# Tapered teams in ascending degree, and x gathered between rounds, in a graph network kernel

## The chip, the core and the metric

The kernel runs on one core of a Trainium2 chip. The metric is the device time of one launch in microseconds (us): the median of three runs, of kernels whose inputs and outputs are the same.

## The reference, cut to what matters

A graph has 6250 nodes and 50,000 random edges, taken both ways, with one loop on each node. `src` and `dst` list 106,250 directed edges. Two networks run one after the other, each with a residual and a layer norm.

```python
x = layernorm(x + moe(x, edges)); x = layernorm(x + gat(x, edges))

def moe(x):                                   # IN 128, H 256, 3 rounds
    h = x @ W_in + b_in
    for l in range(3):
        agg = segment_sum(h[src], dst) / deg
        logits = concat([h, agg]) @ router_W[l] + router_b[l]      # 8 experts
        gates = softmax of the two largest logits, else 0
        weak = relu(agg @ weak_W[l] + weak_b[l])                   # 4 experts, 256 -> 256
        strong = relu(agg @ W1[l] + b1[l]) @ W2[l] + b2[l]         # 4 experts, 256 -> 512 -> 256
        h = h + sigmoid(h @ conf_W[l] + conf_b[l]) * sum(gates * experts)
    return h @ W_out + b_out                                       # 256 -> 128
def gat(x): two attention layers over the same edges, 4 heads of 32, then 1 head of 128
```

## The kernel before

The nodes are sorted by degree and cut into 49 groups of 128, one node to a partition. A group needs as many *slots* as its largest node has neighbours, at least 8: 798 slots in all by the reference's degrees, padded to 800. One slot is one gather by POOL of 128 rows out of a table in memory (L591). The slots land in `ring`, 32 slots in units of four; a body of the gather loop is one turn of the ring. DVE sums a group's slots (`aggregate`), and each unit that it has read raises `ring_free`; ahead of slot 2 of a unit POOL waits until that unit's earlier content has been read. So POOL can be up to 30 slots ahead of DVE. SP waits for the landed gathers and tells DVE (`tell`), copies the lists of row numbers, and loads each round's weights. There are five such passes over the 800 slots: three rounds of the MoE network (`hidden_tab`), two attention layers (`gat_tab`).

A round first makes the *own states* on PE (L1633, L1644): each group's state is turned and multiplied by its half of the router. Then it goes team by team, a team being four groups (12 teams of four and one of one). In `step`, PE turns the aggregated rows (L1655), makes the router product (L1665) and turns it back (L1672, `turn_logits`), and makes the four weak (L1691, L1693) and four strong experts (L1681, L1704, L1706) for all groups of the team. ACT moves products out of PSUM with relu and gates. DVE in the same step aggregates the *next* team, one group in each quarter of the step (`gather_next`), ranks this team's experts (`rank_experts`, `weigh_experts`), and adds the experts' results to `h_res` (`add_strong` L925, `add_weak` L934). So DVE is one team ahead of PE, and POOL up to 30 slots ahead of DVE. After the last group `fill_up` frees the padding slots. ACT stores each finished team into the next round's table. POOL's next round waits for all these stores (`table_done`), since any row may be asked for.

The table of each round is in the order of the groups. Which rank by degree stands at which position is set by `rank_i` in the preparation: position times 12 modulo 49, so that the round goes four times from light to heavy groups (8 to 34, 10 to 25, 10 to 23, 9 to 22 slots).

In round 2 the step also projects the finished team to 128 columns (`turn_state`, `project`: L1724, L1726). DVE adds x to it and takes the layer norm's sums (`residual` L990, `variances` L1002, `normalize` L1009); twelve of the 13 residuals lie in the last two steps. The rows of x are gathered by POOL (49 gathers, L628) into the ring's memory once round 2's slots are read.

## Time and profile before

| | us |
|---|---|
| median of 3 runs (5828.79 to 5833.21) | 5830.27 |
| the profiled execution, its own time | 5846.44 |
| its span | 5844.8 |
| preparation, to the start of round 0 | 296.5 |
| round 0, round 1 | 1120.6, 1108.8 |
| round 2 with the passage to the attention layers | 1183.2 |
| the two attention layers and the end | 2135.7 |

Over the span PE is busy 55%, DVE 58%, ACT 21%, POOL 71%. PE has hardly any work in the attention layers; its share is near full in the rounds. A busy share says little here, since the stages differ: the windows by round and stage are read first, and then single instructions of a step, of the head and of the tail of a round.

### The profile page before, as it was taken

How to read it: one execution, taken by the hardware profiler on the slowest of the kernel's cores; microseconds unless marked ns; L12 is line 12 of the kernel's file. 1: busy time of each engine (PE TensorE's matmuls, PEld its weight loads, DVE VectorE, ACT ScalarE, POOL GpSimd, SP SyncE). 2: the span in 40 equal slices, each digit the busy share in tenths (PEclk: the TensorE clock that was granted, in tenths of full speed). 3: DMA queues.
4: the chain of work that ended last, by engine and by line, in shares of the span. 5: the costliest groups of instructions: out<-in, count | busy, mean ns of one | idle time of the engine just before them, and what ended most of it. 6: DMA issues, size and time to landing. Idle time of an engine off the chain costs nothing.

```text
span 5844.8 us, 59667 instructions
## 1 busy us (share of the span) xinstructions
PE 3228.9 (55%) x11995; PEld 2036.3 (35%) x11995; DVE 3414.8 (58%) x6741; ACT 1202.4 (21%) x2737; POOL 4173.8 (71%) x4323
## 2 busy tenths in 40 slices
PE   4088899999879899989899999200000000000000
PEld 3064555557545555565565566200000000000000
DVE  3246766773656676536566665555565556566563
ACT  1022323333223233323333333200000000000000
POOL 7777777772777777557777776477777767777777
PEclk8579999998889999979999999655555555555555
DMA  4244444441443333233333332222222222222221
GB/s 110 79 137 107 112 113 109 109 109 50 143 108 111 107 111 108 81 113 104 101 103 99 103 96 65 56 59 59 59 59 59 59 46 55 55 56 56 55 55 50
DMA packets 249575, 500.72 MB, mean 86 GB/s; under 512 B 104203, under 2 KB 133444, under 8 KB 249050
## 3 DMA queue, kind: packets, MB, share of 16 engines
q0 software_dynamic: 176592, 446.04, 29.2%
q1 hardware_dynamic: 56234, 33.56, 2.2%
q10 hardware_dynamic: 16608, 19.67, 0.9%
q14 instruction: 105, 0.86, 0.1%
q8 instruction: 36, 0.59, 0.0%
HBM read 464.21 MB, written 34.76 MB: 85 GB/s over the span
## 4 chain that ended last, share of the span: by engine, by line
POOL 26%; PE 22%; issue 16%; DVE 13%; DVEq 12%; DMA 5%; ACT 2%; ACTq 0%; POOLq 0%; SPq 0%
POOL ring L591 23%; PE ps_w1a L1681 4%; PE ps_w1b L1681 4%; PE ps_gate L1706 3%; DMA ring<-gat_tab,stage 3%; PE ps_wide L1706 3%; DVE ps_wide L1139 3%; PE ps_weak_a L1693 2%; PE ps_weak_b L1693 2%; DMA ring<-hidden_tab,stage 2%; DVEq L887 2%; DVE ps_wide L934 2%; DVEq L1171 1%; DVEq L1181 1%; DVEq L1184 1%
## 5 line engine op out<-in xcount | busy, mean ns | idle before, releaser
L591 POOL DMA_INDIRECT ring<-hidden_tab,stage x2400 | 2320.5, 967 | 950.5 <-issue 889.9
L591 POOL DMA_INDIRECT ring<-gat_tab,stage x1600 | 1542.3, 964 | 590.6 <-issue 547.9
L890 DVE TENSOR_TENSOR ps_wide<-ps_wide,ring 128x1024 f32<-128x1024 f32 x450 | 558.7, 1242 | 209.7 <-SPq L418 125.0
L1681 PE MATMUL ps_w1a<-agg_team_t,wbuf 128*128 128x512 f32 (+1 forms) x1248 | 562.0, 573 | 7.3 <-ACT strong L1347 5.9
L1706 PE MATMUL ps_gate<-wbuf,strong 128*128 128x256 f32 x2400 | 561.4, 380 | 0.0
L1810 PE MATMUL ps_w1a<-ident,agg_team_t 128*128 128x128 f32 x28 | 7.8, 434 | 998.5 <-DVE agg_team_t L1217 998.5
L1681 PE MATMUL ps_w1b<-agg_team_t,wbuf 128*128 128x512 f32 (+1 forms) x1248 | 556.0, 568 | 0.0
L1706 PE MATMUL ps_wide<-wbuf,strong 128*128 128x256 f32 x2304 | 537.2, 379 | 0.0
L1706 PEld LDWEIGHTS ps_gate<-wbuf,strong 128*128 128x128 f32 x2400 | 433.5, 191 | 111.6 <-issue 47.7
L1499 ACT ACTIVATE ps_gate<-shifted 128x36 f32<-128x36 f32 x296 | 60.4, 204 | 1864.4 <-DVEq L1128 1851.2
L1706 PEld LDWEIGHTS ps_wide<-wbuf,strong 128*128 128x128 f32 x2304 | 415.3, 190 | 78.5
L1145 DVE TENSOR_REDUCE h_res<-ps_wide 128x1188 f32 (+1 forms) x296 | 410.6, 1387 | 0.1
L934 DVE TENSOR_REDUCE ps_wide<-weak 128x256 f32<-128x1024 f32 x147 | 285.0, 1939 | 183.3 <-ACT weak L1368 167.1
L1139 DVE TENSOR_TENSOR ps_wide<-ring,ps_gate 128x1056 f32<-128x1056 f32 x296 | 372.9, 1260 | 0.0
L1347 ACT ACTIVATE strong<-ps_w1a,b_t 128x512 f32<-128x512 f32 (+1 forms) x312 | 206.9, 663 | 746.3 <-PE ps_w1a L1681 746.3
L1810 PEld LDWEIGHTS ps_w1a<-ident,agg_team_t 128*128 128x128 f32 x28 | 5.0, 216 | 1000.5 <-DVE agg_team_t L1217 1000.5
L894 DVE SCALAR_TENSOR_TENSOR ps_wide<-ring,before_cut,ps_wide 128x256 f32<-128x256 f32 x588 | 246.6, 484 | 176.3 <-SPq L418 134.5
L1681 PEld LDWEIGHTS ps_w1a<-agg_team_t,wbuf 128*128 128x128 f32 x1248 | 229.7, 190 | 309.5 <-issue 299.4
L1681 PEld LDWEIGHTS ps_w1b<-agg_team_t,wbuf 128*128 128x128 f32 x1248 | 231.5, 190 | 275.5 <-issue 275.5
L1111 DVE TENSOR_TENSOR score<-ring,h_res 128x32 f32 (+1 forms) x296 | 57.2, 193 | 440.5 <-SPq L422 384.4
L1693 PE MATMUL ps_weak_a<-wbuf,agg_team_t 128*128 128x512 f32 x588 | 288.2, 614 | 0.0
L1693 PE MATMUL ps_weak_b<-wbuf,agg_team_t 128*128 128x512 f32 x588 | 278.5, 596 | 0.0
(353 smaller groups left out, 4524.4 us busy)
## 6 DMA issues: line engine op xcount, KB each, us to landing
ring<-hidden_tab,stage POOLq DMA_INDIRECT x2400, 2.8
ring<-gat_tab,stage POOLq DMA_INDIRECT x1600, 2.5
hidden_tab<-h_res ACTq DMA_DIRECT2D x24, 512.0 KB, 3.0
hidden_tab<-h_res SPq DMA_DIRECT2D x12, 512.0 KB, 7.5
wbuf<-in_L_gnn_strong_W SPq DMA_DIRECT2D x6, 1024.0 KB, 9.6
wbuf<-in_L_gnn_strong_W SPq DMA_DIRECT2D x12, 512.0 KB, 13.7
gat_tab<-h_res ACTq DMA_DIRECT2D x7, 476.0 KB, 3.7
gat_tab<-h_res ACTq DMA_DIRECT2D x12, 272.0 KB, 2.4
```

What stands on the lines that cost most here:

```text
L591: return pool.indirect_dma_start(out=ring[:, b, 0:width], out_offset=None, in_=table, in_offset=bass.IndirectOffsetOnAxis(ap=stage[:, half ...
L887: dve.drain()
L890: nc.vector.tensor_tensor(wide_s, wide_s, rows(u), ALU.add).then_inc(ring_free, 1)
L894: nc.vector.scalar_tensor_tensor(wide_s[:, b, :], slot(last, b), before_cut[:, bass.ds(g + 1, 1), b:b + 1].rearrange("p a s -> p (a s)"), ...
L934: nc.vector.tensor_reduce(wide[:, 0:H], weak[j % 2][:].rearrange("p e n -> p n e"), AX.X, ALU.add)\
L1139: last = nc.vector.tensor_tensor(terms[:, 0:GSLOTS, :, :], rows_of(unit)[:, :, 0:HEADS * HC].rearrange("p s (h c) -> p s h c", c=HC), p[:, ...
L1145: nc.vector.tensor_reduce(sums(g), terms.rearrange("p s h c -> p (h c) s"), AX.X, ALU.add)
L1347: nc.scalar.activation(strong[s % 2][:, c, 0:size * P], ps_w1[c % 2][:, 0:size * P], ACT.Relu, bias=b1_t[:, k:k + 1]).then_inc(relu_ready, 1)
L1499: nc.scalar.activation(ps_gate[:, 0:(GSLOTS + 1) * HEADS], shifted[:].rearrange("p s h -> p (s h)"), ACT.Exp).then_inc(p_ready, 1)
L1681: last = mm(ps_w1[c % 2][:, 0:size * P], w1_w[:, k, s, c * P:(c + 1) * P], agg_team_t[:, k, 0:size * P], start=k == 0, stop=k == 1)
L1693: last = mm(ps_weak[x][:], agg_team_t[:, k, j * P:(j + 1) * P], wk_w[:, k, x * 512:(x + 1) * 512], start=False, stop=k == 1)
L1706: last = mm(o, strong[s % 2][:, c, j * P:(j + 1) * P], w2_w[:, c, s, :], start=False, stop=c == 3)
```

## The change

**Order and teams.** Position is now 48 less the rank, so that the groups stand in ascending degree: 8, 9, 10, 10, 11, 11, 12, 12, 12, 13 (four), 14 (five), 15 (four), 16 (five), 17 (five), 18 (four), 19 (four), 20, 20, 21, 21, 22, 22, 23, 25, 34 slots. The teams are of 1, 2, ten times 4, 3, 2, 1 groups (15 turns). After each team 8, 27, 71, 121, 175, 232, 293, 357, 425, 496, 571, 651, 716, 764, 798 slots have been read. Turns 3 to 10 are a loop, the others are written out.

**Router.** The team's router product is made the right way round at once (8 short products for a team of four), without ACT's copy and PE's turning. The bias, which ACT added in that copy, is now a product with one row of depth for each group, in the own states.

**Ranks first.** In the last four turns DVE ranks this team's experts and adds the first weak result before it aggregates for the next team.

**x.** Of the 49 gathers of x, 20 stand after round 0 and 29 after round 1, as soon as the ring is free; SP stores them to `x_tab` in five pieces, and the next round's gather into slot 7 waits until they are stored. When round 2's slots are read, SP loads them back.

**Residuals.** Three stand in the last step of round 2, ten after it ahead of the variances of the first 46 groups, two behind.

```diff
-STRIDE = 12
-TEAMS = GROUPS // TEAM
+SIZES = (1, 2) + (TEAM,) * 10 + (3, 2, 1)
+TURNS = len(SIZES)
+LOOP = (3, 11)
+X_PIECES = ((0, 8), (8, 20), (20, 32), (32, 44), (44, 49))
-EARLY = (TEAMS - 1) * TEAM
+EARLY = FIRST_OF[TURNS - 2]
...
+                if r in (1, 2):
+                    for a, b in (X_PIECES[0:2], X_PIECES[2:])[r - 1]:
+                        if a == 0:
+                            sp.wait_ge(ggathered[GUNITS - 1], 16 * GSLOTS)
+                        else:
+                            sp.wait_ge(x_landed[(a - GSLOTS) // (3 * BATCH)], 16 * (b - a))
+                        sp.dma_start(x_tab[:, a:b, :], x_ring[:, a:b, :]).then_inc(x_stored, 16)
+                if r == LAYERS:
+                    sp.wait_ge(ring_free, bodies * (UNITS * LAYERS) + UNITS)
+                    for c, (a, b) in enumerate(X_PIECES):
+                        sp.dma_start(x_ring[:, a:b, :], x_tab[:, a:b, :]).then_inc(x_back[c], 16)
...
                     for b in range(RING):
+                        if r in (1, 2) and half == 0 and b == X_FROM:
+                            pool.wait_ge(x_stored, 16 * (2, len(X_PIECES))[r - 1])
+                            pool.sem_inc(half_begun, 1)
...
-                if r == LAYERS - 1:
-                    pool.wait_ge(ring_free, bodies * (UNITS * LAYERS) + UNITS)
+                if r < 2:
+                    pool.wait_ge(ring_free, bodies * (UNITS * (r + 1)) + UNITS)
                     pool.sem_inc(half_begun, 1)
-                    pool.wait_ge(agg_ready, LAYERS * BATCHES)
-                    for g in range(GROUPS):
+                    for g in (range(0, 20), range(20, GROUPS))[r]:
...
-            nc.vector.tensor_scalar(rank_i[:, 0, :], rank_i[:, 0, :], 1.0, float(STRIDE), ALU.add, ALU.mult)
+            nc.vector.tensor_scalar(rank_i[:, 0, :], rank_i[:, 0, :], -1.0, float(GROUPS - 1), ALU.mult, ALU.add)
...
-                    gather_next(0)
-                    if after == 1:
-                        fill_up(r)
-                    if tail:
-                        add_strong(r, q - 1, NS - 1, TEAM)
-                    rank_experts(r, q, size)
+                    if not rank_first:
+                        gather_next(0)
+                    if t:
+                        add_strong(r, q - 1, NS - 1, before, q * TEAM + (FIRST_OF[t - 1] - t * TEAM))
+                    rank_experts(r, q, size, g)
                     weigh_experts(r, q, size)
-                    add_weak(r, q, 0, size)
+                    add_weak(r, g, 0, tile(0))
+                    if rank_first:
+                        gather_next(0)
+                        if t == TURNS - 2:
+                            fill_up(r)
                     for s in range(1, NS):
                         gather_next(s)
                         between()
-                        add_strong(r, q, s - 1, size)
-                        between()
+                        add_strong(r, q, s - 1, size, g)
...
-                step(TEAMS - 1, TEAM, 1, meanwhile=range(0, 6))
-                step(TEAMS, 1, 0, meanwhile=range(6, TEAMS))
+                for t in range(LOOP[1], TURNS):
+                    step(t, t, True, meanwhile=range(0, 3) if t == TURNS - 1 else ())
                 if r == LAYERS - 1:
+                    for q in range(3, TURNS - 2):
+                        residual(q)
                     variances(0, EARLY)
...
                 for j in range(size):
+                    o = ps_mo[q % 2][:, j * 16:j * 16 + NE + 1]
+                    mm(o, ones_row[:], rt_bias[0:1, r, :], start=True, stop=False)
                     for k in range(2):
-                        last = mm(ps_mo[q % 2][:, j * 16:j * 16 + NE + 1], (h_team_t, agg_team_t)[q % 2][:, k, j * P:(j + 1) * P], rt_w[:, r, k, :],
-                                  start=k == 0, stop=k == 1)
+                        last = mm(o, (h_team_t, agg_team_t)[q % 2][:, k, j * P:(j + 1) * P], rt_w[:, r, k, :], start=False, stop=k == 1)
...
-                    last = mm(lg, rt_w[:, r, 2 + k, :], agg_team_t[:, k, 0:size * P], start=k == 0, stop=k == 1)
-                last.then_inc(lgT_ready, 1)
+                    for k in range(2):
+                        last = mm(ps_weak[1][:, j * 16:j * 16 + NE + 1], agg_team_t[:, k, j * P:(j + 1) * P], rt_w[:, r, 2 + k, :], start=k == 0, stop=k == 1)
```

Three places in the order of the instructions, before and after. First PE's own states, where `ps_gate` takes the router products of four groups; before:

```order
L1633 MATMUL ps_weak_a<-ident,h_res 128x128 x4
L1633 MATMUL ps_weak_b<-ident,h_res 128x128 x4
L1644 MATMUL ps_gate<-rt_w,h_team_t 128x9 x8
L1633 MATMUL ps_w1a<-ident,h_res 128x128 x4
L1633 MATMUL ps_w1b<-ident,h_res 128x128 x4
```

After:

```order
L1653 MATMUL ps_weak_b<-ident,h_res 128x128 x4
L1664 MATMUL ps_gate<-rt_bias,ones_row 128x9
L1666 MATMUL ps_gate<-rt_w,h_team_t 128x9 x2
L1664 MATMUL ps_gate<-rt_bias,ones_row 128x9
L1666 MATMUL ps_gate<-rt_w,h_team_t 128x9 x2
```

A bias product of its own stands ahead of each group's two router products, 49 in a round. Next POOL's queue at the end of round 2, where `in_x` is x and `perm` lists its rows in the order of the groups; before:

```order
L591 DMA ring<-hidden_tab,stage 128x256 x2
L620 ISA
L620 COMPARE_AND_BRANCH
L624 ISA
L628 DMA ring<-in_x,perm 128x128 x49
```

The same queue at the end of round 0, after:

```order
L607 DMA ring<-hidden_tab,stage 128x257 x2
L639 ISA
L639 COMPARE_AND_BRANCH
L643 ISA
L646 DMA ring<-in_x,perm 128x128 x20
```

Twenty of the 49 gathers stand between round 0 and round 1 now, and 29 between round 1 and round 2. Last, DVE at the end of round 2, where a residual is the four rows from the addition into `ring` to `BN_AGGR`; before:

```order
L925 TENSOR_TENSOR h_res<-h_res,x_res 128x256
L990 TENSOR_TENSOR ring<-h_res,ring 128x512
L992 MEMSET h_res 128x4x4
L994 BN_STATS ln_st<-ring 128x6 x4
L997 BN_AGGR ln_mv<-ln_st 128x2 x4
L1002 TENSOR_SCALAR ln_r<-ln_mv 128x44
L925 TENSOR_TENSOR h_res<-h_res,scaled_d 128x256
```

After:

```order
L1004 BN_AGGR ln_mv<-ln_st 128x2 x4
L997 TENSOR_TENSOR ring<-h_res,ring 128x384
L999 MEMSET h_res 128x3x4
L1001 BN_STATS ln_st<-ring 128x6 x3
L1004 BN_AGGR ln_mv<-ln_st 128x2 x3
L1009 TENSOR_SCALAR ln_r<-ln_mv 128x46
L934 TENSOR_TENSOR h_res<-h_res,scaled_d 128x256
```

These are the last two of ten residuals that now follow each other, ahead of the variances of 46 groups and of the addition that ends the round.

## Rows read from the trace of the kernel before

**Rows 1.** Windows, rounds: us, busy PE PEld DVE ACT POOL, PEclk, DMA, GB/s

```profile
296.50:1417.10 1120.60, 1020.70 (x3628) 631.20 (x3629) 705.60 (x1404) 338.16 (x704) 776.88 (x800) 0.93 0.39 106
1417.10:2525.90 1108.80, 1013.90 (x3628) 626.36 (x3629) 673.99 (x1205) 336.83 (x704) 772.10 (x800) 0.93 0.37 106
2525.90:3709.10 1183.20, 1092.85 (x4167) 695.06 (x4167) 719.64 (x1389) 392.70 (x852) 820.97 (x849) 0.95 0.35 99
```

**Rows 2.** Same columns, round 1: own states, tail after the last gather

```profile
1417.10:1473.80 56.70, 56.62 (x294) 56.36 (x294) 23.61 (x46) 16.81 (x39) 40.73 (x43) 0.55 0.47 147
...
2439.10:2525.90 86.80, 81.93 (x338) 54.45 (x338) 28.13 (x67) 31.01 (x74) 0.00 (x0) 1.00 0.05 15
```

**Rows 3.** Windows of L591, three rounds and GAT: us, POOL busy, PEclk

```profile
304.20:1329.50 1025.30, 776.88 (x800) 0.93 0.42 114
1420.20:2439.10 1018.90, 772.10 (x800) 0.93 0.39 114
2528.90:3565.50 1036.60, 771.52 (x800) 0.95 0.37 107
3709.10:4722.60 1013.50, 769.18 (x800) 0.51 0.26 58
```

**Rows 4.** Timeline (start, us, engine, line) of round 1's last gather

```profile
2438.11 0.95 POOL L591 DMA_INDIRECT ring<-hidden_tab,stage  x1 [0.30 <-issue]
```

**Rows 5.** Timeline, PE, round 1: own states, and the first team's first instruction

```profile
1450.68 3.42 PE L1644 MATMUL ps_wide<-rt_w,agg_team_t 128*128 128x9 f32 x16
1453.95 1.09 PE L1633 MATMUL ps_weak_a<-ident,h_res 128*128 128x128 f32 x4
...
1489.06 1.09 PE L1655 MATMUL ps_w1a<-ident,x_res 128*128 128x128 f32 x4 [15.33 <-DVE x_res L905]
```

**Rows 6.** Timeline, PE: a full step of round 1, the next step

```profile
2014.73 0.60 PE L1655 MATMUL ps_w1a<-ident,x_res 128*128 128x128 f32 x4
...
2025.19 1.05 PE L1672 MATMUL ps_weak_b<-ident,logit_t 9*128 9x9 f32 x8
...
2091.66 0.60 PE L1655 MATMUL ps_w1a<-ident,x_res 128*128 128x128 f32 x4
```

**Rows 7.** Timeline, PE, round 2: a one-row product and its neighbour

```profile
3657.51 0.48 PE L1724 MATMUL ps_w1a<-b_out_r,ones_row 1*128 1x128 f32 x2
3657.93 0.71 PE L1726 MATMUL ps_w1a<-w_out,x_res 128*128 128x128 f32 x4
```

**Rows 8.** Timeline, DVE and PE: the end of round 1

```profile
2446.04 0.35 DVE L905 TENSOR_SCALAR x_res<-part,rdeg 128x256 f32<-128x256 f32 x1
...
2500.31 0.27 PE L1655 MATMUL ps_w1a<-ident,x_res 128*128 128x128 f32 x1
...
2525.92 0.63 PE L1633 MATMUL ps_w1a<-ident,h_res 128*128 128x128 f32 x4 [0.85 <-ACT scaled_d L1356]
```

**Rows 9.** Timeline, DVE: inside the step of rows 6

```profile
2029.14 0.35 DVE L905 TENSOR_SCALAR x_res<-part,rdeg 128x256 f32<-128x256 f32 x1 [0.26 <-issue]
...
2045.59 1.65 DVE L884 TENSOR_SCALAR ps_wide<-ring,from_cur 128x256 f32 x4 [0.37 <-issue]
...
2062.37 1.65 DVE L884 TENSOR_SCALAR ps_wide<-ring,from_cur 128x256 f32 x4 [0.36 <-SPq L418]
```

**Rows 10.** Timeline, PE, round 2: the starts of two steps that follow each other

```profile
3214.33 0.60 PE L1655 MATMUL ps_w1a<-ident,x_res 128*128 128x128 f32 x4
...
3296.35 0.60 PE L1655 MATMUL ps_w1a<-ident,x_res 128*128 128x128 f32 x4
```

**Rows 11.** Timeline, PE, POOL, DVE: round 2's end, GAT's first gather

```profile
3631.06 0.27 PE L1655 MATMUL ps_w1a<-ident,x_res 128*128 128x128 f32 x1
...
3636.97 0.95 POOL L628 DMA_INDIRECT ring<-in_x,perm  x1 [0.30 <-issue]
...
3664.74 0.19 DVE L1002 TENSOR_SCALAR ln_r<-ln_mv 128x44 f32<-128x44 f32 x1
...
3709.15 0.94 POOL L591 DMA_INDIRECT ring<-gat_tab,stage  x1 [71.23 <-issue]
```

More of the change, by code:

```diff
@@ L64 @@
 TEAM = 4
-TEAMS = GROUPS // TEAM
-BATCHES = TEAMS + 1
-STORES = 2 * BATCHES + BATCHES
+SIZES = (1, 2) + (TEAM,) * 10 + (3, 2, 1)
+TURNS = len(SIZES)
+FIRST_OF = tuple(sum(SIZES[:t]) for t in range(TURNS + 1))
+LOOP = (3, 11)
+X_FROM = (RING * HP - GROUPS * IN) // HP
+X_PIECES = ((0, 8), (8, 20), (20, 32), (32, 44), (44, 49))
+BATCHES = -(-GROUPS // BATCH)
+STORES = 2 * TURNS + BATCHES
 SROWS = 64
@@ L311, in gnn_kernel @@
         x_landed = [sem(f"x_landed{c}") for c in range(4)]
+        x_stored, x_back = sem("x_stored"), [sem(f"x_back{c}") for c in range(len(X_PIECES))]
         block = ctx.enter_context(nc.Block())
@@ L1014, in _, with step @@
             for r in range(LAYERS):
-                def step(q, size, after, tail=True, meanwhile=()):
+                def step(q, t, rank_first=False, meanwhile=()):
+                    size, before, after = SIZES[t], SIZES[t - 1] if t else 0, SIZES[t + 1] if t + 1 < TURNS else 0
+                    g = q * TEAM + (FIRST_OF[t] - t * TEAM)
+                    spare = list(meanwhile)
                     def gather_next(j):
                         if j < after:
-                            done = aggregate(r, q + 1, j)
+                            done = aggregate(r, q + 1, q * TEAM + (FIRST_OF[t + 1] - t * TEAM + j), j)
                             if j == after - 1:
@@ L1369, in weak_relu @@
                     if e % 2:
[L1370 to L1381 removed]
+                        last.then_inc(weak_copied, 1)
@@ L1393, in take_z, with step, at, weak_of @@
                                      ACT.Copy).then_inc(z_ready, 1)
             for r in range(LAYERS):
-                def step(q, size, after, tail=True):
-                    if tail:
-                        scale_strong(r, q - 1, TEAM, NS - 1)
+                def step(q, t):
+                    size, before = SIZES[t], SIZES[t - 1] if t else 0
+                    def at(k):
+                        return q * TEAM + (FIRST_OF[k] - t * TEAM)
+                    def weak_of(j):
+                        if j < size:
+                            weak_relu(r, q, at(t), j, (FIRST_OF[t] + j + r * GROUPS) % 2)
+                    if t:
+                        scale_strong(r, q - 1, before, NS - 1)
@@ L1421, in step @@
                     scale_strong(r, q, size, 2)
-                    if tail and r == LAYERS - 1:
-                        take_z(q - 1, TEAM)
-                    if size > 1:
-                        weak_relu(r, q, size, 3)
+                    if t and r == LAYERS - 1:
+                        take_z(q - 1, before, (q - 1) * TEAM + (FIRST_OF[t - 1] - (t - 1) * TEAM))
+                    weak_of(3)
                 if r == 0:
@@ L1434, in _ @@
                     own_take(r, q)
[L1435 to L1440 removed]
+                for t in range(LOOP[0]):
+                    step(t, t)
+                with act.Fori(LOOP[0], LOOP[1]) as q:
+                    step(q, LOOP[0])
+                for t in range(LOOP[1], TURNS):
+                    step(t, t)
+                scale_strong(r, TURNS - 1, 1, NS - 1)
                 if r < LAYERS - 1:
[L1442 removed]
+                    keep_state(r, TURNS - 1, 1, GROUPS - 1)
             def all_rstd(count, first, last):
@@ L1627, in own_turn @@
                 else:
-                    pe.wait_ge(h_done, (r - 1) * BATCHES + q + 1)
+                    pe.wait_ge(h_done, (r - 1) * TURNS + sum(first < q * BATCH + size for first in FIRST_OF[:TURNS]))
                 for k in range(2):
@@ L1730, in _, with step @@
             for r in range(LAYERS):
-                def step(q, size, after, tail=True):
-                    projects = tail and r == LAYERS - 1
-                    if tail:
-                        second(r, q - 1, TEAM, NS - 1)
+                def step(q, t):
+                    size, before = SIZES[t], SIZES[t - 1] if t else 0
+                    g = q * TEAM + (FIRST_OF[t] - t * TEAM)
+                    projects = t and r == LAYERS - 1
+                    if t:
+                        second(r, q - 1, before, NS - 1)
                     turn_agg(r, q, size)
-                    router(r, q, size)
+                    router(r, q, size, g)
                     strong_first(r, q, size, 0)
-                    turn_logits(r, q, size)
-                    weak_experts(r, q, size, 0)
+                    weak_experts(r, q, g, 0)
                     for s in range(1, NS):
@@ L1766, in _ @@
                 pe.wait_ge(s_wts, 16 * WT_DMAS * (r + 1))
-                step(0, TEAM, TEAM, False)
-                with pe.Fori(1, TEAMS - 1) as q:
-                    step(q, TEAM, TEAM)
-                step(TEAMS - 1, TEAM, 1)
-                step(TEAMS, 1, 0)
-                second(r, TEAMS, 1, NS - 1)
-            turn_state(TEAMS, TEAMS, 1, 16)
-            project(TEAMS, 1)
+                for t in range(LOOP[0]):
+                    step(t, t)
+                with pe.Fori(LOOP[0], LOOP[1]) as q:
+                    step(q, LOOP[0])
+                for t in range(LOOP[1], TURNS):
+                    step(t, t)
+                second(r, TURNS - 1, 1, NS - 1)
+            turn_state(TURNS - 1, TURNS - 1, 1, 16)
+            project(TURNS - 1, 1)
             def batch_operand(b):
```

249 lines of the change are left out of this document (111 added, 138 removed).

## The prediction

> **What bounds the kernel now.** I read first the windows over the three message-passing rounds [rows 1], then the stages of round 1 [rows 2], then the gathers [rows 3], and only after that single instructions. Call E the moment at which PE begins a round's own states, G the end of POOL's last row gather of that round. Round 1 runs from E = 1417.1 to 2525.9, 1108.8 us, with PE busy for 1013.9 and POOL for 772.1 (POOL's busy time leaves out what it needs to issue the next gather) [rows 1]. The 800 gathers of round 1 take 1018.9 us, 1.274 each [rows 3]; one that waits for nothing takes 1.25 (0.95 busy after 0.30 between) [rows 4], so POOL is held for only some 19 us in the whole round. Two limits thus lie almost on each other: POOL's 800 gathers, and PE's own states plus 12 full steps plus a short one. Outside the gathers stand a head, in which PE makes own states for 56.7 us at a granted clock of 0.55 (the 1.2 GHz level) [rows 2] and then waits 15.33 for the first team [rows 5], and a tail from G to the next round, 86.8 us, in which POOL does nothing [rows 2]. The change goes for the tail. The question is what it does to the balance of POOL and PE ahead of it.
>
> **Why the old order balances.** The old order deals groups of every degree through the round: by the reference's degrees a team of four holds about 50 to 76 slots, and the ring of 32 slots evens out the rest. A PE step over four groups takes 76.9 us (2014.73 to 2091.66) [rows 6], so PE takes a group every 19.2 us, the time of 15 gathers. In ascending order the first 24 groups hold 309 of the 798 slots: POOL needs 309 x 1.27 = 392 us for them, PE 24 x 19 = 456 and its head. The second half is the reverse: 489 slots are 620 us of POOL, 25 groups 475 of PE. POOL can run ahead only by the ring (30 slots) and by the one team that DVE aggregates ahead. So the light half goes at PE's pace and the heavy half at POOL's; the two no longer overlap as they did.
>
> **The sum, round 1.**
> *Own states.* The router's bias becomes 49 products with one row of depth (one per group). The router product of 128x9 beside it takes 3.27 us for 16 instructions at the half clock (1450.68 to 1453.95), 0.204 each, two to a product: 0.41 [rows 5]. The only one-row product of the trace, that of the output bias, takes 0.48 for 2 instructions where its full-depth neighbour takes 0.71 for 4 [rows 7], 1.35 times as much each. So I take 0.41 x 1.35 = 0.55, with 0.41 and twice the 0.42 by which the next product follows it at the full clock as ends: 27 us (20 to 41). The first team is now one group of 8 slots, ready some 18 us after E, so the wait of 15.33 is gone: the first step starts at E + 56.7 + 27 = E + 84, against E + 72 before.
> By the Trainium skill ("TensorE: Matmul & The Clock Gate", "Wait — 56ns, not 53.3ns?") the sequencer's floor is about 62 ns per matmul; if only that counted, the 49 would cost an estimated 6 us and the total would come out 63 lower. The rows of 0.204 and 0.24 per instruction speak against it, and no sum here uses it.
> *Small teams.* A step over one group takes 25.6 us (2500.31 to 2525.92) [rows 8]; with its first products at the half clock I take 26.8. In the step over two groups DVE must aggregate four groups for the third team. It takes 16.1 from the end of one aggregate, over ranks, gates and a weak addition, to the next (2029.49 to 2045.59), and 16.8 from group to group (2045.59 to 2062.37) [rows 9]; of these 16.8, 11.6 are the aggregate itself at 16 slots, about 10 at 11 slots. 16 + 4 x 10 is 56, about 57 with what stays of the second group's additions, where PE needs only about 40.
> *Full steps.* The turning of the logits goes (1.05 busy [rows 6]) and the router is 8 short products instead of 4 wide, the same within 0.1: 76.0 a step. Three of them, 228. The sixth turn thus starts at E + 84 + 27 + 57 + 228 = E + 396.
> *Where POOL is held last.* In that turn DVE first aggregates the next team's first group (to slot 247), then ranks, and frees ring slots again 32.5 us into the step (2014.73 to 2045.59 + 1.65 [rows 6, 9]), 31.7 without the logits. POOL stands at slot 274, the freed 244 + 30. From there 526 gathers remain, and teams of 61 slots and more (77 us) no longer hold POOL: 526 x 1.268 = 667 (1.25 to 1.274: 658 to 670). That is E + 1095; the same count from the turn before gives 1087.
> *Ranks first.* In the last four turns DVE ranks before it aggregates, and holds the ring for some 32 us where its lead is worth 33 to 38. I take 3 us for each of three holds, 9 (0 to 15). G = E + 1104, against E + 1022.0 before.
> *Tail.* The last aggregate ends 7.3 us after G (2446.39) [rows 8], then a one-group step of 25: next round at G + 33 = E + 1137, **28 us later** than before. So the tail gives 54 back and the head takes 82.
>
> **Round 0.** Its gathers take 1025.3, 1.283 each [rows 3], 526 of them 675, and its own states 8.8 more (DVE's note of places lies in it). E + 92.5 + 27 + 57 + 228 + 31.7 + 675 + 9 + 33 = 1153, against 1120.6 [rows 1]: +33.
>
> **Round 2 and the passage to GAT.** The step with the projection takes 82.0 (3214.33 to 3296.35) [rows 10], 81.2 after; own states are 56 + 27. G = 83 + 27 + 57 + 244 + 32 + 667 + 9 = E + 1119. Before, the last turn starts at 3631.06, 65.6 after its G (3565.5 [rows 3]); variances are taken 33.7 later and GAT's first gather 44.4 after these [rows 11]. The residuals, once six in each of the last two steps, now come three in the last step and ten in a row after it, ahead of the variances: about 2 us each, some 15 more on that path (48.5 for 33.7). The last turn starts at G + 8 to 14. GAT starts at G + 14 + 48.5 + 44.4 = G + 107 = E + 1226, against 1183.2: +43 (36 to 45).
>
> **What costs nothing.** The 49 gathers of x ended at 3636.97, beside PE's last step [rows 11], so the tail did not wait for them; taking them out gains nothing by itself. In the passages they cost POOL 20 and 29 gathers (25 and 36 us), of which the second outlasts the passage by some 9, and slot 7 of the next round waits for the store. Behind that wait on POOL stand all later gathers. But POOL is held by the ring early in the light half anyway, so this is taken up; without that cover it is 9 to 15 us in all. SP's stores and loads queue with its ring copies, one dispatch each. GAT's first pass gathers its 800 rows in 1013.5, 1.267 each [rows 3], held for some 13 us only; POOL bounds it in any order: 0 ± 5. Dropping the ranks' division in the preparation: -1.
>
> **Sum:** 33 + 28 + 43 - 1 = +103. Profiled run 5846.4 + 103 = 5949; the median of the runs lies 16 lower, so 5830.3 + 103 = **5933 us**. With the unknowns at their ends (bias products 20 to 41, holds 0 to 15, pitch, GAT) each round moves by -20 to +22: 5870 to 6000.
> The Trainium skill ("Perfetto Trace Analysis", "Optimization Strategy") says that kernels with several regimes may gain by interleaving them. Ascending order takes such an interleaving apart, and [rows 1, 3] show both engines near full through the old round.
>
> **Rivals.**
> *The head is nearly free (faster).* If bias products hide in PE's waits for ACT's copies (-27), the step over two groups takes PE's 40 instead of DVE's 57, and ranks first holds nothing (-9), POOL is held 53 us less in each round: 103 - 159 = -56, 5774. The point is the time by which POOL is held: rounds are shorter when G moves by under 54 us, the tail's gain. For it: ACT and PE alternate in own states. Against: PE's loads fill 56.36 of those 56.70 us [rows 2], and 24 light groups at 19 us stand regardless. Without any holding the tails alone would give -145, 5685. Together 0.10.
> *It balances.* Bias at the sequencer's floor (-21) and no holds (-9) in each round: 103 - 90 = +13, 5843; with a little more, no change. 0.10 for 5818 to 5858.
> *Clock.* In small teams PE waits, and the own states stood at the 1.2 GHz level. If that lasts through the first three steps, PE's 65 busy us of the first two double in part, +45 a round: 6068. Against: the clock is 0.93 over the whole round, of which the first 57 us stood at 0.55 [rows 1, 2]. 0.07.
> *The store stands in the way.* If slot 7's wait isn't covered, +9 to 15: 5945, within my range.
> *Not what it says:* slots or teams sized otherwise; the sizes and the order follow from the degrees, 0.01.
>
> **How the numbers follow.** Forecast (5858 to 6000) 0.72; balance 0.10; faster case 0.10; clock and other excess 0.08. Range 5845 to 6005. A measurement of this kernel tells about 0.2%, 12 us, from no change: faster 0.10, same 0.06, slower 0.84.
>
> **What would show it.** In the profile after: own states of 80 to 85 us; POOL waiting long in the first 430 us of a round and hardly later; G at 1090 to 1120 after E; next round 30 to 36 after G; x gathers right behind round 0 and 1; PE idle between steps in the second half. A round shorter than 1100, or POOL unheld in its first third, would prove me wrong.

## The result, and the profile after

The changed kernel takes 6006.9 us (median of 8 runs, 6003.0 to 6014.0) against 5832.2 for the kernel before on the same chip: 1.030 times the time, 95% interval 1.029 to 1.031. It is slower, as forecast, but by 175 us where 103 were forecast, and 2 us above the range of 5845 to 6005.

The rounds first, then the own states and the tail of round 1, in the columns of [rows 1, 2]:

```profile
297.50:1466.80 1169.30, 1063.81 (x3901) 704.83 (x3901) 708.39 (x1438) 337.82 (x731) 788.22 (x819) 0.90 0.38 102
1466.80:2623.70 1156.90, 1058.56 (x3900) 699.93 (x3900) 678.59 (x1239) 337.58 (x731) 788.71 (x823) 0.90 0.36 104
2623.70:3865.50 1241.80, 1142.81 (x4439) 769.22 (x4439) 723.28 (x1427) 394.25 (x887) 777.12 (x809) 0.91 0.34 96
...
1466.80:1556.50 89.70, 89.69 (x392) 83.64 (x392) 13.38 (x26) 16.85 (x38) 44.70 (x48) 0.53 0.43 138
2587.20:2623.70 36.50, 30.62 (x156) 23.71 (x154) 17.26 (x37) 12.10 (x34) 20.19 (x22) 0.95 0.32 76
```

The three rounds grew by 48.7, 48.1 and 58.6 us, 155 in all. The own states of round 1 take 89.7 us for 56.7. Its tail fell from 86.8 to 36.5, as the change means it to; the head and the gathers together took twice that. The row gathers (L607 now) of the three rounds and of GAT's first pass, as in [rows 3]:

```profile
305.30:1431.90 1126.60, 769.79 (x800) 0.90 0.39 104
1470.10:2587.50 1117.40, 767.33 (x800) 0.90 0.36 105
2634.10:3764.30 1130.20, 769.44 (x800) 0.92 0.34 98
3865.50:4881.90 1016.40, 767.80 (x800) 0.51 0.26 58
```

In round 1 POOL is busy for nearly the same time (767 us for 772) and takes 1117 for 1019. So it is held for some 98 us more, twice what the tail gave back. Single instructions of round 1 (timeline, columns as in [rows 4]; E is 1466.8):

```profile
1499.43 0.59 PE L1664 MATMUL ps_gate<-rt_bias,ones_row 1*128 1x9 f32 x2
1499.95 1.02 PE L1666 MATMUL ps_gate<-rt_w,h_team_t 128*128 128x9 f32 x4
1500.90 0.59 PE L1664 MATMUL ps_gate<-rt_bias,ones_row 1*128 1x9 f32 x2
...
1556.81 0.44 PE L1676 MATMUL ps_w1a<-ident,x_res 128*128 128x128 f32 x1 [0.32 <-issue]
...
1557.50 0.35 DVE L917 TENSOR_SCALAR x_res<-part,rdeg 128x256 f32<-128x256 f32 x1 [57.17 <-PE ps_w1b L1676]
...
1579.71 0.94 POOL L607 DMA_INDIRECT ring<-hidden_tab,stage  x1 [52.43 <-DVE ps_wide L896]
...
1639.58 1.09 PE L1676 MATMUL ps_w1a<-ident,x_res 128*128 128x128 f32 x4 [14.35 <-DVE x_res L917]
...
1874.58 0.60 PE L1676 MATMUL ps_w1a<-ident,x_res 128*128 128x128 f32 x4
...
1876.64 1.95 PE L1687 MATMUL ps_weak_b<-rt_w,agg_team_t 128*128 128x9 f32 x16 [1.03 <-ACT agg_team_t L1340]
1878.45 3.48 PE L1696 MATMUL ps_w1a<-agg_team_t,wbuf 128*128 128x512 f32 x4
1881.72 2.10 PE L1696 MATMUL ps_w1b<-agg_team_t,wbuf 128*128 128x512 f32 x4
...
1908.98 0.94 POOL L607 DMA_INDIRECT ring<-hidden_tab,stage  x1 [6.11 <-DVE ps_wide L896]
...
1952.57 0.60 PE L1676 MATMUL ps_w1a<-ident,x_res 128*128 128x128 f32 x4
...
2427.71 0.94 POOL L607 DMA_INDIRECT ring<-hidden_tab,stage  x1 [10.14 <-DVE ps_wide L896]
...
2586.28 0.95 POOL L607 DMA_INDIRECT ring<-hidden_tab,stage  x1 [0.30 <-issue]
...
2596.91 0.31 PE L1676 MATMUL ps_w1a<-ident,x_res 128*128 128x128 f32 x1 [0.37 <-DVE x_res L917]
...
2623.73 0.63 PE L1653 MATMUL ps_w1a<-ident,h_res 128*128 128x128 f32 x4 [0.88 <-ACT scaled_d L1370]
```

POOL's holds in round 1 stand at few places (these times include the 0.30 that any gather has ahead of it). The first is 52 us, ahead of slot 46: DVE has begun to aggregate for the second turn and then waits 57 us for PE's first turn, which comes only behind the own states, and it frees no further slots until it has ranked that turn's experts. Four more of 4 to 13 us follow; the last of the light half, 6.1, lies ahead of slot 274 at E + 442. Then no hold is over 1 us until slot 678 (10.1, in the first turn that ranks first) and one of 5.5 at slot 746. The step over two groups ends with PE waiting 14.35 for DVE.

And a thing that was not expected: right behind the router's 8 short products (16 instructions) the next row of PE takes 3.48 us for its usual 1.9. The windows over PE in that step (us, PE busy, granted clock, DMA, GB/s) say why:

```profile
1878.40:1881.90 3.50, 3.50 (x7) 0.55 0.38 111
...
1887.00:1950.00 63.00, 63.00 (x221) 1.00 0.35 101
```

The granted clock is 0.55 for these 3.5 us, the 1.2 GHz level, behind a wait of 1.03 for ACT and 1.8 us of 9-column products; from 1887.0 to the end of the step it is 1.00. Not every step has such a fall. Of the five full steps of round 1 behind the first, three have one and take 78.0. The fifth turn has none and takes 76.3; the eighth has none either and takes 78.3, since PE waits 1.8 for DVE there.

### The profile page after: what moved, and what is told of

It reads as the page before. It is cut to its first block, busy times and chain, and to the rows that moved or that the text cites. A ratio compares the mean times of both kernels' runs of the same rounds, so it can differ in the third digit from the quotient of the medians.

```text
span 6006.7 us, 61061 instructions
## 1 busy us (share of the span) xinstructions
PE 3365.6 (56%) x12811; PEld 2257.2 (38%) x12811; DVE 3427.9 (57%) x6844; ACT 1204.3 (20%) x2826; POOL 4158.4 (69%) x4323
## 4 chain that ended last, share of the span: by engine, by line
PE 31%; POOL 26%; issue 14%; DVE 10%; DVEq 9%; DMA 5%; ACT 2%; POOLq 1%; ACTq 0%; SPq 0%
POOL ring L607 23%; PE ps_w1a L1696 6%; PE ps_w1b L1696 5%; PE ps_gate L1720 4%; DMA ring<-gat_tab,stage 3%; PE ps_wide L1720 3%; DVE ps_wide L1158 3%; PE ps_weak_a L1707 2%; PE ps_weak_b L1707 2%; PE ps_weak_b L1687 1%; DMA ring<-hidden_tab,stage 1%; PE ps_wide L1666 1%; PE ps_gate L1666 1%; DVEq L1203 1%; DVEq L1190 1%
## 5 line engine op out<-in xcount | busy, mean ns | idle before, releaser
L607 POOL DMA_INDIRECT ring<-hidden_tab,stage x2400 | 2306.6, 961 | 1078.4 <-issue 703.0
L607 POOL DMA_INDIRECT ring<-gat_tab,stage x1600 | 1541.2, 963 | 627.5 <-issue 580.5
L1696 PE MATMUL ps_w1a<-agg_team_t,wbuf 128*128 128x512 f32 (+3 forms) x1440 | 624.4, 560 | 14.8 <-ACT strong L1361 10.8
L1720 PE MATMUL ps_gate<-wbuf,strong 128*128 128x256 f32 x2688 | 629.9, 380 | 0.0
L1696 PE MATMUL ps_w1b<-agg_team_t,wbuf 128*128 128x512 f32 (+3 forms) x1440 | 584.9, 530 | 0.0
L1720 PEld LDWEIGHTS ps_gate<-wbuf,strong 128*128 128x128 f32 x2688 | 486.2, 191 | 115.4 <-issue 41.8
L1720 PE MATMUL ps_wide<-wbuf,strong 128*128 128x256 f32 x2016 | 470.4, 379 | 0.0
L1720 PEld LDWEIGHTS ps_wide<-wbuf,strong 128*128 128x128 f32 x2016 | 363.4, 190 | 68.7
L1696 PEld LDWEIGHTS ps_w1a<-agg_team_t,wbuf 128*128 128x128 f32 x1440 | 278.6, 205 | 279.4 <-issue 243.5
L1361 ACT ACTIVATE strong<-ps_w1a,b_t 128x512 f32<-128x512 f32 (+3 forms) x360 | 219.3, 609 | 805.8 <-PE ps_w1a L1696 805.7
L1696 PEld LDWEIGHTS ps_w1b<-agg_team_t,wbuf 128*128 128x128 f32 x1440 | 278.1, 202 | 269.4 <-issue 251.5
L1361 ACT ACTIVATE strong<-ps_w1b,b_t 128x512 f32<-128x512 f32 (+3 forms) x360 | 219.4, 609 | 300.5 <-PE ps_w1b L1696 298.5
## 6 DMA issues: line engine op xcount, KB each, us to landing
wbuf<-in_L_gnn_strong_W SPq DMA_DIRECT2D x6, 1024.0 KB, 10.1
```

The costliest lines, as they stand in the source:

```text
L607: return pool.indirect_dma_start(out=ring[:, b, 0:width], out_offset=None, in_=table, in_offset=bass.IndirectOffsetOnAxis(ap=stage[:, half ...
L1361: nc.scalar.activation(strong[s % 2][:, c, 0:size * P], ps_w1[c % 2][:, 0:size * P], ACT.Relu, bias=b1_t[:, k:k + 1]).then_inc(relu_ready, 1)
L1696: last = mm(ps_w1[c % 2][:, 0:size * P], w1_w[:, k, s, c * P:(c + 1) * P], agg_team_t[:, k, 0:size * P], start=k == 0, stop=k == 1)
L1720: last = mm(o, strong[s % 2][:, c, j * P:(j + 1) * P], w2_w[:, c, s, :], start=False, stop=c == 3)
```

## The experiments

All were run beside the kernel before, which took 5830.7 to 5833.1 there; ratios are to it, with their 95% interval. So differences between two runs of the table are good to some 3 us.

| run | us | ratio |
|---|---|---|
| the change | 6006.9 | 1.030 (1.029 to 1.031) |
| e1 order alone, on the kernel before | 5941.1 | 1.019 (1.017 to 1.020) |
| e2 the change in the old order | 5968.4 | 1.023 (1.022 to 1.025) |
| e3 bias on DVE | 5943.6 | 1.019 (1.017 to 1.021) |
| e4 no ranks first | 6056.0 | 1.038 (1.037 to 1.040) |
| e5 router behind the first expert | 5969.4 | 1.023 (1.022 to 1.025) |
| e6 residuals spread | 5997.6 | 1.029 (1.027 to 1.030) |
| e7 x in the tail | 6026.4 | 1.033 (1.031 to 1.035) |
| e8 dealt, 3 + 4 x 10 + 3 + 3 | 5742.8 | 0.985 (0.983 to 0.986) |
| e9 e8 ascending | 5907.3 | 1.013 (1.011 to 1.015) |
| e10 e8 in the old order | 5767.5 | 0.989 (0.987 to 0.991) |
| e11 e8 with the teams of the change | 5818.2 | 0.997 (0.996 to 0.999) |
| e12 the kernel before, dealt | 5803.4 | 0.995 (0.993 to 0.997) |

**e1, the order alone.**

```diff
-            nc.vector.tensor_scalar(rank_i[:, 0, :], rank_i[:, 0, :], 1.0, float(STRIDE), ALU.add, ALU.mult)
+            nc.vector.tensor_scalar(rank_i[:, 0, :], rank_i[:, 0, :], -1.0, float(GROUPS - 1), ALU.mult, ALU.add)
...
```

> The kernel before with the groups in ascending degree and nothing else changed: twelve teams of four and one of one, the router and the x gathers as before. Theory A (the order itself takes most of the loss, because the light half goes at the pace of PE's steps of 76.9 us while POOL is held by the ring, and the heavy half at POOL's): POOL is held by 30 us or more a round in the first 300 slots, the rounds grow by some 30 us each, 5900 to 5950 in all. Theory B (the order costs little by itself; the small first teams, the 49 bias products and the falls of the clock behind the short router products carry the loss): below 5860.

Round 1 (windows) and its gathers (L590), and one hold of POOL:

```profile
1447.10:2590.90 1143.80, 1008.70 (x3628) 623.00 (x3629) 674.59 (x1205) 336.72 (x704) 766.53 (x800) 0.92 0.35 103
...
1450.20:2500.60 1050.40, 766.49 (x800) 0.92 0.38 110
...
1626.55 0.94 POOL L590 DMA_INDIRECT ring<-hidden_tab,stage  x1 [12.58 <-DVE ps_wide L877]
```

5941, inside theory A. The gathers take 1050 for 1019 and the round grows by 35, while PE's busy time hardly changes (1008.7 for 1013.9): the order alone does it. Five holds of 3 to 13 us lie ahead of slots 86 to 230; none behind is over 1.2.

**e2, the change in the old order.**

```diff
-            nc.vector.tensor_scalar(rank_i[:, 0, :], rank_i[:, 0, :], -1.0, float(GROUPS - 1), ALU.mult, ALU.add)
+            nc.vector.tensor_scalar(rank_i[:, 0, :], rank_i[:, 0, :], 1.0, float(STRIDE), ALU.add, ALU.mult)
...
```

> The changed kernel with the old order (position = rank + 1 times 12 modulo 49), all else as changed. Theory A in its strong form (the order is the whole loss): POOL is held for less than 30 us a round, the tail stays at some 37, and the time falls below 5850. Theory B (PE's added work is a limit of its own: with T0 at E + 90 and small teams PE ends as late in any order): 5950 to 6000, with POOL held in the first 50 slots for some 50 us as in the changed kernel.

The gathers of round 1 and the first hold, then the tails of e2 and of e1 (windows, as in [rows 2]):

```profile
1455.50:2550.20 1094.70, 773.05 (x800) 0.90 0.37 106
...
1565.28 0.95 POOL L608 DMA_INDIRECT ring<-hidden_tab,stage  x1 [52.48 <-DVE ps_wide L903]
```

```profile
2549.90:2601.60 51.70, 45.61 (x227) 35.28 (x227) 25.17 (x55) 19.70 (x53) 24.16 (x26) 1.00 0.22 64
```

```profile
2500.30:2590.90 90.60, 70.48 (x288) 46.63 (x289) 28.49 (x68) 28.27 (x70) 0.01 (x1) 0.91 0.08 16
```

5968, theory B. The hold of 52 us at slot 46 has nothing to do with the order: the ring is full until DVE goes on to the later teams, and DVE waits for PE's first turn. So the change carries two losses, each of which is most of the whole when alone: the order 110 us, the rest 138, both 175. They overlap by 73. Ahead of G they hardly do: in round 1 G comes 31 us later by the order, 76 by the rest and 98 by both. The overlap lies in the tail, which is 91 with the order alone, 52 with the rest alone and 36.5 with both. In e2 PE starts its last turn 26 us behind G without waiting for DVE, in the change 10 behind G; so the tail of the change comes down to 36.5 only where the heavy groups come last. Over the three rounds some 9 us of overlap lie ahead of G and some 64 in the tails.

**e3, the bias products off PE's path.**

```diff
...
+                nc.vector.tensor_tensor(logit[:, 0:size, :], logit[:, 0:size, :], rt_bias[:, r:r + 1, :].to_broadcast([P, size, NE + 1]), ALU.add)
...
-                    mm(o, ones_row[:], rt_bias[0:1, r, :], start=True, stop=False)
...
```

> The changed kernel without the 49 bias products on PE; DVE adds the bias to a team's logits instead (one small addition a turn, some 0.5 us). If the products stand on the path as the prediction has them, PE's first turn starts some 30 us earlier in each round (E + 60 for E + 90) and so does everything behind it: 5915 to 5935. If PE's own states were waiting on ACT anyway, or another limit takes over at once: above 5980.

The window of the own states up to the first turn, and that turn's first instruction:

```profile
1444.90:1513.40 68.50, 52.10 (x295) 51.87 (x296) 13.50 (x26) 16.73 (x39) 44.77 (x48) 0.58 0.58 181
...
1513.35 0.45 PE L1677 MATMUL ps_w1a<-ident,x_res 128*128 128x128 f32 x1 [16.40 <-issue]
```

63 us come back, but 5944 is 9 above the expected range. PE's own states end at E + 52.1 for E + 89.7, but the first turn begins only 21.5 earlier, at E + 68.5, after a wait of 16.4. It is a wait for weights, though the row names no releaser: the kernel has PE wait for all of a round's weights ahead of the first turn. SP issues them from E + 46, when the ring's first turn has been gathered, DMA then moves 340 to 400 GB/s, and the last of the eight loads lands at E + 68.3. In the change it lands at E + 67.8, under the bias products; it is what stands next in the head.

**e4, no ranks first.**

```diff
...
-                    step(t, t, True, meanwhile=range(0, 3) if t == TURNS - 1 else ())
+                    step(t, t, False, meanwhile=range(0, 3) if t == TURNS - 1 else ())
```

> The changed kernel with DVE aggregating before it ranks in the last four turns too, as in all others. If the late holds of POOL (15 us a round behind slot 640) are what ranks first costs, and it gains nothing: G comes 10 to 13 earlier and the time falls by 20 to 40, to some 5970 to 5985. If ranks first pays because PE's last short turns wait for the gates: G comes earlier by as much, but the tail from G to the next round grows from 37 to 60 or more, and the time rises to 6030 to 6060.

```profile
2588.88 0.95 POOL L607 DMA_INDIRECT ring<-hidden_tab,stage  x1 [0.30 <-issue]
...
2630.19 0.27 PE L1678 MATMUL ps_w1a<-ident,x_res 128*128 128x128 f32 x1
...
2657.48 0.63 PE L1655 MATMUL ps_w1a<-ident,h_res 128*128 128x128 f32 x4 [0.85 <-ACT scaled_d L1372]
```

The late holds go (1 us in all behind slot 640 for 16), and G comes 12 us earlier; the last turn now begins 40.4 us after it for 9.7, and the tail is 67.7 for 36.5. The time rises by 49, as the second case expected. Ranks first costs some 15 us a round at POOL and saves 31 at the end. Without it the last teams wait for their gates behind an aggregate that waits for POOL: ahead of the last turn DVE waits 31 us in all for gathers to land, and PE 26.3 for ACT's gated weak result.

**e5, the router behind the first strong expert.**

```diff
...
-                    router(r, q, size, g)
                     strong_first(r, q, size, 0)
+                    router(r, q, size, g)
```

ACT's part follows: it takes the first relu ahead of the logits.

> The changed kernel with a team's short router products behind its first strong expert instead of ahead of it, so that they stand between long products and not behind PE's wait for ACT. In the changed kernel the granted clock falls to the 1.2 GHz level for 3.4 us right behind these products and a full step takes 78.0. Theory A (the short run behind a wait draws the clock down): the falls inside steps that PE bounds are gone, their steps take 76.5 or less, T5 comes 6 to 8 us earlier, 5965 to 5990. Theory B (the short products draw the clock down wherever they stand, or the short steps alone do): steps stay at 78, 6000 to 6015.

The start of the same turn as above, after which PE's steps are 76.3:

```profile
1863.58 0.60 PE L1676 MATMUL ps_w1a<-ident,x_res 128*128 128x128 f32 x4
...
1865.73 1.98 PE L1694 MATMUL ps_w1a<-agg_team_t,wbuf 128*128 128x512 f32 x4 [1.11 <-ACT agg_team_t L1340]
1867.54 1.88 PE L1694 MATMUL ps_w1b<-agg_team_t,wbuf 128*128 128x512 f32 x4
...
1872.69 1.51 PE L1685 MATMUL ps_weak_b<-rt_w,agg_team_t 128*128 128x9 f32 x13
```

Theory A, 37 us. The wait for ACT is still there (1.11), but behind long products the same short ones no longer come with a fall of the clock in PE's full steps (76.3 each for the four from the fourth turn on, where the change has 78.0 and once 76.3). Between the two profiled executions 30 us go: 4 in round 0, 8 in round 1, of which 7 stand at G, 16 in round 2, where the change's full steps took up to 84.8 and are 81.4 now, and the rest in the preparation. The 37 are thus what the move is worth; that every one of them is the clock is not shown.

**e6, the residuals spread.**

```diff
...
+IN_NEXT = 2 * (4 - max(1, SIZES[-1] - 1))
...
-                    step(t, t, True, meanwhile=range(0, 3) if t == TURNS - 1 else ())
+                    step(t, t, True, meanwhile=range(0, IN_NEXT) if t == TURNS - 2 else range(IN_NEXT, min(IN_NEXT + 6, TURNS - 2)) if t == TURNS - 1 else ())
...
```

`IN_NEXT` is 6 here.

> The changed kernel with the residuals of round 2 spread again, six in each of the last two steps, as the kernel before has them, and one behind. If the ten in a row stand on the path to the variances (ten by about 2 us), the variances come 15 to 20 us earlier and the time falls to 5985 to 5993. If PE's last step or the loads of x end later than they, the time stays within 5 us of 6007.

9 us, about half of what was expected and between the two cases. The variances stand 39.3 us after the last turn begins for 47.9 in the change (3824.42 against 3776.53, below), 8.6 earlier. That the other half of the ten residuals lay in time that DVE would have waited anyway is likely, but not shown.

**e7, x in the tail as before.**

```diff
-                if r < 2:
+                if r == LAYERS - 1:
...
-                    for g in (range(0, 20), range(20, GROUPS))[r]:
+                    for g in range(GROUPS):
```

> The changed kernel with all 49 gathers of x behind round 2 as in the kernel before; no stores, no loads back, no wait at slot 7. If taking them out of the tail is worth something now that the tail is short (POOL needs 64 us for them from G + 9, and GAT begins at G + 102), the last residuals wait for them and the time rises by 10 to 20, to 6017 to 6027. If they cost more in the passages than they free, it falls to 5990 or less. If they are hidden in either place: within 5 us of 6007.

POOL's last gather of x and the variances in e7, then the last turn and the variances in the change:

```profile
3840.46 0.94 POOL L633 DMA_INDIRECT ring<-in_x,perm  x1 [0.30 <-issue]
...
3844.89 0.19 DVE L996 TENSOR_SCALAR ln_r<-ln_mv 128x46 f32<-128x46 f32 x1
```

```profile
3776.53 0.27 PE L1676 MATMUL ps_w1a<-ident,x_res 128*128 128x128 f32 x1
...
3824.42 0.19 DVE L1009 TENSOR_SCALAR ln_r<-ln_mv 128x46 f32<-128x46 f32 x1
```

19 us slower: with the short tail the residuals wait for POOL, and the variances follow the last gather of x by 4 us. The passages cost next to nothing: in the change the gathers begin 3.3 after E in round 1 and 10.4 in round 2, no gather waits at slot 7, and POOL is held later anyway. Of the change's parts this one does what it is for.

**e8, what the runs point to.** Teams of about equal slots, few small teams, and none of the costs that e3 and e5 showed; ranks first is left out:

```diff
...
+STRIDE = 44
...
-SIZES = (1, 2) + (TEAM,) * 10 + (3, 2, 1)
+SIZES = (3,) + (TEAM,) * 10 + (3, 3)
...
-            nc.vector.tensor_scalar(rank_i[:, 0, :], rank_i[:, 0, :], -1.0, float(GROUPS - 1), ALU.mult, ALU.add)
+            nc.vector.tensor_scalar(rank_i[:, 0, :], rank_i[:, 0, :], 1.0, float(STRIDE), ALU.add, ALU.mult)
...
```

The edits of e3, e4, e5 and e6 are in it too.

> What the runs so far point to, together: the changed kernel with teams of 3, ten times 4, 3, 3; the groups dealt by position = rank + 1 times 44 modulo 49, so that each team holds about the same number of slots; bias on DVE; router behind the first strong expert; no ranks first; residuals spread. Theory A (a round is bound by PE's work and POOL's gathers side by side, and both the order and PE's extra work cost because they take the two apart): POOL is hardly held, G at E + 1020 to 1030, rounds of 1080 to 1090, 5740 to 5780, below the kernel before. Theory B (short last teams by themselves cost more than they bring, in any order): 5820 or more.

The rounds, the gathers of round 1 (L609), and its last turn:

```profile
294.80:1383.00 1088.20, 1008.32 (x3625) 649.27 (x3674) 707.15 (x1417) 329.45 (x691) 787.65 (x820) 0.93 0.41 111
1383.00:2471.80 1088.80, 1002.28 (x3626) 644.37 (x3676) 674.78 (x1218) 329.00 (x691) 800.06 (x829) 0.93 0.38 112
2471.80:3607.30 1135.50, 1065.73 (x4164) 701.21 (x4213) 718.94 (x1401) 384.34 (x839) 769.12 (x800) 0.96 0.36 104
...
1388.20:2403.70 1015.50, 771.78 (x800) 0.93 0.39 115
...
2410.57 0.87 PE L1690 MATMUL ps_w1a<-ident,x_res 128*128 128x128 f32 x3 [5.92 <-DVE x_res L925]
...
2471.75 0.63 PE L1668 MATMUL ps_w1a<-ident,h_res 128*128 128x128 f32 x4 [0.86 <-ACT scaled_d L1385]
```

5742.8, 264 below the change and 1.5% below the kernel before. In round 1 no gather waits beyond the 0.30 that each has ahead of it; what 1015.5 has over 800 x 1.25 are 33 gathers whose issue took over 1 us. PE waits 5.92 for the last team and starts it 7 us after the last gather: both engines end together, and 61 of the 68 us of the tail are the step over that team of three.

**e9 to e12, one thing put back or taken alone.** e9 puts ascending order back into e8, e10 the old order (12 for 44), e11 the teams of the change; e12 is the kernel before with 44 for 12 and nothing else.

> The best kernel so far (5743) with one thing put back: the groups in ascending degree. Theory A (the order costs by itself, by the hold of POOL in the light half): POOL is held by 30 to 50 us a round in the first 300 slots, rounds of 1115 to 1130, 5850 to 5890. Theory B (order hardly matters once PE's extra work is gone): below 5780.

5907: the order alone costs 164 us in the best kernel, more than the theory's 107 to 147 and more than e1's 110; why more is not shown. Round 1's G comes 44 us later and the round is 46 longer; rounds 0 and 2 grow by 50 and 64. By the Trainium skill ("Perfetto Trace Analysis", "Optimization Strategy") stages with different limits may gain by being interleaved; e8 against e9 agrees, with 164 us.

> The best kernel so far with the old order (12 for 44): ramps of twelve groups instead of teams of equal slots. If any order that mixes light and heavy groups within the reach of the ring is as good: within 10 us of 5743. If equal teams matter by themselves, since DVE needs 97 to 100 us for a team with the heaviest groups in the old order: 5765 to 5785.

5767.5, 25 above e8: teams of equal slots are worth that over ramps, as the second case expected, but not by the cause that it named. Rounds 1 and 2:

```profile
1389.50:2476.90 1087.40, 1000.15 (x3625) 643.07 (x3675) 674.95 (x1218) 329.23 (x691) 795.88 (x829) 0.93 0.39 112
```

```profile
2476.90:3632.10 1155.20, 1077.53 (x4164) 711.91 (x4213) 719.44 (x1401) 384.75 (x839) 773.12 (x801) 0.95 0.36 102
```

DVE's slow step is back in round 1 (103 us for the team with the heaviest groups, as 96.6 and 99.6 in the kernel before), yet that round is 1 us shorter than in e8. The loss lies in round 0 (7) and round 2 (20).

> The best kernel so far with the teams of the change (1, 2, ten of 4, 3, 2, 1) instead of 3, ten of 4, 3, 3. Theory: steps of one and two groups take 27 and 40 to 65 us where their share of a full step is 19 and 38, two more turns for PE: 20 to 30 us a round, 5800 to 5830. Rival: short last teams make the tail short and pay for it, within 15 us of 5743.

5818, 75 above e8, as the theory expected; the rounds are 30, 15 and 34 us longer. POOL is held 22 us ahead of slot 50. The tail of round 1 is 65 us for 68: without ranks first the short last teams shorten it as little as in e4. No run has this order with short last teams and ranks first.

> The kernel before with 44 for 12 in the order, one constant, nothing else. If equal teams take the two slow steps of some 97 us out of each round and POOL's tail then bounds it: 5 to 25 us faster, 5805 to 5827. If the tail of 87 us behind the last gather stays and the head was hidden by it: within 5 us of 5832.

5803.4, 29 us below the kernel before by one constant, a little more than expected. Rounds 1 and 2:

```profile
1411.20:2514.40 1103.20, 1005.07 (x3580) 625.61 (x3630) 673.54 (x1205) 336.68 (x704) 769.79 (x800) 0.94 0.37 106
2514.40:3675.70 1161.30, 1084.29 (x4118) 695.12 (x4167) 719.15 (x1388) 392.30 (x852) 821.20 (x849) 0.95 0.36 101
```

Here too the slow steps stay (96 and 98 us in round 1), and round 2 gives most: it is 22 us shorter, rounds 0 and 1 are 6 shorter each. POOL's waits in round 2, 21 us in the kernel before, are gone.

## Why the prediction was right in its mechanism and wrong in its size

The account by its own steps, round 1:

| step | predicted | measured |
|---|---|---|
| first turn begins (bias products) | E + 84 | E + 90.0 |
| one group, then two | 27 + 57 | 28.1 + 54.6 |
| three full steps | 3 x 76 | 80.7 + 78.0 + 76.3 |
| sixth turn begins | E + 396 | E + 407.8 |
| last hold of the light half, at slot 274 | + 31.7 | + 34.4 |
| gathers from there to G, with ranks first | 667 + 9 | 663.3 + 15.0 |
| G to the next round | 33 | 36.5 |
| round | 1137 | 1156.9 |

**What held.** The light half at PE's pace, the slot at which POOL is held last (274, to the slot, in rounds 0 and 1; in round 2 two shorter holds follow, at 338 and 402), the short tail, DVE bounding the step over two groups, x costing nothing in the passages: each has its number above, and e1 shows the order doing it by itself. The gathers behind slot 274 came out by two errors that nearly cancel: 4 us less of pitch, 6 more of holds. And of the 19 us for which the prediction had POOL held in the old round 1, its waits beyond the 0.30 are 3; the rest are slow issues. Of the rivals none came as described. The clock's is the nearest: the time lies in the part above the range, to which the prediction had given 0.08 for the clock and other excess, but the low clock stood elsewhere. The window from E + 6 (columns of [rows 1]):

```profile
1472.60:1564.70 92.10, 91.33 (x375) 84.07 (x374) 14.26 (x32) 16.90 (x41) 41.58 (x44) 0.50 0.39 124
```

So it was low for 92 us, through the own states and the first 8 us of the step over one group, as the sum had it, and low again for 20 us around the start of the first full step (E + 163 to E + 183), but not through the first three. The rival on the other side fell at the point that the prediction named: G moved by 98.4 us in round 1, far over 54.

**What failed.** Several terms were too small, and nearly all erred in one direction. The step that failed is the full step, put at 76.0 because "the router is 8 short products instead of 4 wide, the same within 0.1". The products do cost about the same (1.95 us for 1.88); what follows them doesn't. The clock's falls were no term of the full step and stood in no end of the range. The three full steps of round 1 took 235 us for 228, the largest error of the table: the first began with 10 us at the low clock, behind PE's wait of 14 for DVE, and the second had a fall behind its router products. The run that moves these products is 37 us faster (e5), and that alone would have kept the time in range. Second, a bias product costs 0.65 us in place, not 0.55 (1.47 from one to the next, 1499.43 to 1500.90, where a group's two products took 3.27 / 4 = 0.82 [rows 5]): 5 us a round, inside its bounds. By the Trainium skill ("TensorE: Matmul & The Clock Gate", "Wait — 56ns, not 53.3ns?") 62 ns a matmul, the floor that it gives for matmuls decoded by the sequencer's own code, would have made it an estimated 0.12; the row of 0.59 for two instructions at the half clock is far from that, as the rows before were. Third, the release at slot 274 and the tail were 3 us each too early, the two attention passes with the end came to +5.5 where 0 ± 5 was taken, and the preparation to +1 for -1.

Rounds 0 and 2 ended 16 us behind their sums, as round 1 did 20; profile against profile the change is +162, where the sum was +103. The last 13 are of another kind. The prediction's stages add up to 5949 for a profiled execution, and it took off the 16 us by which the profiled execution of before lay above its median. But that was a property of that one execution: the changed kernel's profiled execution took 6008.3, 1.4 above its median, and those of e1 to e12 lie between 2 below and 9 above theirs. So the excess should have counted as an uncertainty of that size. Without these 13 us the time would have been in the range, as that of e5 is.

**What the prediction left out.** It named PE's added work and the order as one chain. e2 shows two causes that overlap by 73 us: undoing the order alone would have brought only 38. And of the gathers of x, "taking them out gains nothing by itself" is true of the tail of before only; in the tail that the change leaves, they would have cost 19 (e7). That x and the tail belong together was to be seen in [rows 11]: POOL's x gathers end 72 us after G, and the new last turn was forecast at G + 14.

## What to carry to other kernels

Where two engines are each near full over a stage, ask of a new order not what it does at the ends but how far the faster one can run ahead: here a ring of 32 slots and one team. So light and heavy work must be mixed within that reach. Sorted, the tail of the change is at its shortest (36.5 us for 52 in the old order), and the kernel is still 38 us slower. A shorter tail is worth its whole length only if the work ahead of it ends no later (e8 has both, the change has one). And how far one profiled execution lies from the median is a property of that execution, not of the kernel.

## What the runs showed of the hardware

In the change's full steps, 16 matmul instructions of 9 columns behind a wait of 1 us are followed by a granted clock of 0.55 for 3.5 us in three of five steps of round 1, though it had been 1.00 for at least 75 us before. The same 16 behind 7 us of 512-column ones are not, in the four full steps of e5 that PE bounds. In the own states, which consist of turns of 128 columns and of products of nine, the clock is 0.53 in the change and 0.55 before. There a product of one row of depth costs no less than one of 128 rows (0.59 for two instructions beside 1.02 for four). Eight loads of 5 MB of weights in all, issued one behind the other beside the gathers, come with DMA traffic of 340 to 400 GB/s for 18 us, and the last lands 22 us after the first issue (e3).
